# Local attention: one projection matmul per chunk for queries and keys of both images, their parts spread by DMA, and the value bias added by VectorE

## The chip, the cores and the metric

The program runs on one core of a Trainium2 chip. A core has TensorE (PE; its weight loads are listed as PEld), VectorE (DVE), ScalarE (ACT), GpSimd (POOL) and SyncE (SP), which here only issues DMAs. The metric is device microseconds of one execution; less is better.

## The reference, cut to what matters

The program computes four layers one after another on an image batch of 2 x 64 x 48 x 48 in float32. Only the first is touched: a local attention in which each pixel attends to the 7 x 7 window around it.

```python
def _L0_conv_ref(x, Wq, bq, Wk, bk, Wv, bv, gamma):
    B, C, H, W = (2, 64, 48, 48)
    CQ = 8
    VIEW = 7
    ...
    q = _conv1x1(x, Wq, bq).reshape(B, CQ, H * W)
    k = _unfold(_conv1x1(x, Wk, bk))
    v = _unfold(_conv1x1(x, Wv, bv))
    energy = jnp.einsum('bcp,bckp->bpk', q, k)
    attn = jax.nn.softmax(energy, axis=-1)
    out = jnp.einsum('bpk,bckp->bcp', attn, v).reshape(B, C, H, W)
    return gamma[0] * out + x
```

`_unfold` collects for each pixel its 49 neighbours, with zeros outside the image; zeros are put around the keys and values after their biases were added. The layers behind it are a full attention with a convolution (three passes), a channel attention with a feed-forward part, and a selective scan.

## The kernel before

Each layer is a stage, and a stage is a row of blocks; all engines meet at the end of a block. In a block each engine works through its own list of instructions in program order and waits on semaphores. The input stays in SBUF as `stream`: 128 partitions (channel of image 0, then of image 1) by 2,304 pixels. The stage `local_attention` has four blocks.

Block 1 loads and turns weights. VectorE clears tiles (L238, L240, and the padded keys `k`, L241). SP waits for the first five and issues nine loads (L215). When all have landed, VectorE copies the eight rows of the query and key weights and biases to three more groups of partitions (L245, twelve copies), TensorE transposes three weight tiles (L256) and VectorE copies them out of PSUM (L248). ScalarE copies the input into the padded tile `xpad` (L222).

Block 2 projects. There are 24 projections (`PROJ`): for each image, each of six chunks of 384 pixels, once for queries and once for keys. `project` (L305) is a matmul that contracts one image's 64 channels; since the weights stand in four groups of 32 columns, its 128 output rows hold the eight query (or key) rows four times. ScalarE adds the bias and rounds all four copies to the shorter type float32r (L333, L329). VectorE then overwrites two of the four groups with what the rounding lost (L346, and L342 twice): queries become (high, high, low, low), keys (high, low, high, low), and a matmul over all groups gives the product at full precision. PSUM banks 0 to 2 take turns, so projection n waits for VectorE's end on n - 3.

Between the projections `values` (L314, L315) makes the values with pixels on partitions: 27 tiles of 108 padded pixels (two rows of 54), three to a group. Each is a matmul over 128 channels of both images and a second one over a single row, `inside` (1 in the image, 0 in the padding), with the bias, which adds it only inside the image. A float32 matmul is two MATMUL instructions and two weight loads in the trace, a float32r one is one. VectorE copies each group to `vt` (L352). The order on TensorE is two projections, one group of values, and so on. GpSimd makes the mask and constants meanwhile.

Block 3 is the attention, 24 steps of two image rows each, both images in a step. GpSimd stages the step's queries in `qs` (L387, L392). TensorE turns the probabilities (L407), turns the step before's result (L422), computes the next step's scores against eight padded rows of keys (L401) and weighs the values (L414). VectorE copies the turned probabilities (L465), adds mask and negates with the maximum (L454), scales (L471) and adds to `stream` (L479); ScalarE does the exponential (L512). SP loads the later layers' weights (L526), 61 DMAs. Block 4 turns those weights.

Of the kernel before, what the change touches and what calls it, by code (L numbers as in the profile page):

```python
# [22 lines left out]
RC = 8  # L23
# [47 lines left out]
def program(nc, io, out):  # L71
    with ExitStack() as ctx:
# [5 lines left out]
        for name, width in (("wq0", P), ("wk0", P), ("wv0", P), ("w1dup", P), ("w2dup", P), ("w3dup", P), ("wqk2", 2 * P),  # L78
                            ("wp2", P), ("wv2", P), ("ones64", P), ("heads", P), ("ones16", P)):
            T[name] = sb(name, [P, width])  # L80
# [10 lines left out]
        for name in ("bq0", "bk0", "gamma0", "bc", "ln1w", "ln1b", "ln2w", "ln2b", "cb3", "bdt", "d3", "gng",  # L91
                     "gnb"):
            T[name] = sb(name, [P, 1])
        T["bv0"] = sb("bv0", [1, P])
# [67 lines left out]
def local_attention(nc, io, T, sem):  # L162
# [5 lines left out]
    with ExitStack() as ctx:  # L168
        def sb(name, shape, dt=F32):
# [3 lines left out]
        nat = {n: sb("nat_" + n, [P, P]) for n in ("wq0", "wk0", "wv0", "w1dup", "w2dup", "w3dup", "wq2", "wk2", "wp2")}  # L173
# [9 lines left out]
        GROUP = P // 4  # L183
# [5 lines left out]
        copied = sem("l0_weights_copied")  # L189
# [14 lines left out]
        zero_tiles = [nat["wq0"], nat["wk0"], T["bq0"], T["bk0"], nat["wv0"]]  # L204
        zero_later = [nat[n] for n in ("w3dup", "wq2", "wk2", "wp2")] + [T["wv2"]]
        grouped = [nat["wq0"], nat["wk0"], T["bq0"], T["bk0"]]
        turns = [(nat[n], T[n]) for n in ("wq0", "wk0", "wv0")]


        with nc.Block() as block:  # L210
# [24 lines left out]
            @block.vector  # L235
            def _(dve):
                for t in zero_tiles:
                    dve.memset(t[:], 0.0).then_inc(zeroed, 1)  # L238
                for t in zero_later:
                    dve.memset(t[:], 0.0)  # L240
                dve.memset(k[:].bitcast(F32), 0.0)  # L241
                dve.wait_ge(loaded, 16 * len(first))
                for t in grouped:
                    for j in range(1, 4):
                        dve.tensor_copy(t[j * GROUP:j * GROUP + CQ, :], t[0:CQ, :]).then_inc(copied, 1)  # L245
                for n, (_, dst) in enumerate(turns):
                    dve.wait_ge(turned, n + 1)
                    dve.tensor_copy(dst[:], PS[:, n, 0:P]).then_inc(evac, 1)  # L248

            @block.tensor  # L250
            def _(pe):
                pe.wait_ge(made, 1)
                pe.wait_ge(loaded, 16 * len(first))
                pe.wait_ge(copied, 3 * len(grouped))
                for n, (src, _) in enumerate(turns):
                    pe.transpose(PS[:, n, 0:P], src[:], ident[:]).then_inc(turned, 1)  # L256
# [9 lines left out]
        PROJ = [(b, c, w) for b in range(B) for c in range(NCH) for w in range(2)]  # L266

        with nc.Block() as block:
# [27 lines left out]
            def _(pe):  # L296
# [21 lines left out]
                for n in range(len(PROJ)):  # L318
                    project(n)
                    if n % 2 and n // 2 < NG:  # L320
                        values(n // 2)

            @block.scalar
            def _(act):
                for n, (b, c, w) in enumerate(PROJ):
                    act.wait_ge(qk_mm, n + 1)
                    ps, bias = PS[:, n % 3, 0:CH], T["bk0" if w else "bq0"]
                    if w:
                        act.activation(k[:, b, PAD + RC * c:PAD + RC * (c + 1), PAD:PAD + W],  # L329
                                       ps.rearrange("p (h w) -> p h w", w=W), ACT.Identity, bias=bias[:]  # L330
                                       ).then_inc(qk_hi, 1)
                    else:
                        act.activation(q[:, b, chunk(c)], ps, ACT.Identity, bias=bias[:]).then_inc(qk_hi, 1)  # L333

            @block.vector
            def _(dve):
                for n, (b, c, w) in enumerate(PROJ):
                    dve.wait_ge(qk_hi, n + 1)
                    if w:
                        for at in (slice(GROUP, 2 * GROUP), slice(3 * GROUP, 4 * GROUP)):  # L340
                            t = k[at, b, PAD + RC * c:PAD + RC * (c + 1), PAD:PAD + W]
                            ins = dve.scalar_tensor_tensor(t, PS[at, n % 3, 0:CH].rearrange("p (h w) -> p h w", w=W),  # L342
                                                           T["bk0"][at, :], t.bitcast(F32), ALU.add, ALU.subtract)
                    else:
                        t = q[2 * GROUP:P, b, chunk(c)]
                        ins = dve.scalar_tensor_tensor(t, PS[2 * GROUP:P, n % 3, 0:CH], T["bq0"][2 * GROUP:P, :],  # L346
                                                       t.bitcast(F32), ALU.add, ALU.subtract)
                    ins.then_inc(qk_lo, 1)
                    if n % 2 and n // 2 < NG:
                        g = n // 2  # L350
                        dve.wait_ge(v_mm, g + 1)
                        dve.tensor_copy(vt[:, g * GV:(g + 1) * GV, :],  # L352
                                        PS[0:KROWS, 4 + g % 2, 0:GV * P].rearrange("p (j c) -> p j c", c=P)
                                        ).then_inc(v_cp, 1)

        qs = sb("qs0", [P, B, 2, 64], F32R)
# [24 lines left out]
        with nc.Block() as block:  # L381
            @block.gpsimd
            def _(pool):
                pool.memset(qs[:].bitcast(F32), 0.0).then_inc(qs_zero, 1)
                pool.wait_ge(qs_zero, 1)
                for b in range(B):
                    pool.tensor_copy(qs[:, b, :, 0:W], q[:, b, 0:2 * W].rearrange("p (y x) -> p y x", x=W)  # L387
                                     ).then_inc(q_staged[b], 1)
                with pool.Fori(1, STEPS) as i:
                    for b in range(B):  # L390
                        pool.wait_ge(scored[b], i)
                        pool.tensor_copy(qs[:, b, :, 0:W],  # L392
                                         q[:, b, bass.ds(i * 2 * W, 2 * W)].rearrange("p (y x) -> p y x", x=W)
# [1462 lines left out]
```

## Time and profile before

| | us |
|---|---|
| three runs | 1863.41, 1879.52 (median), 2415.2 |
| the profiled execution | 1862.39 |
| its span, from the first to the last instruction | 1860.1 |
| block 2, from its first projection to VectorE's last operation | 12.62 to 85.49 |

A row of the timeline gives the start in us from the span's start, the length in us, the engine, the line of the kernel, the operation, the tiles (out<-in), the shape, how many instructions were merged into the row, and in brackets how long the engine had idled before the first of them and what ended that. A row of the windows gives busy us and, as (x...), the instructions of each engine in a stretch, the clock granted to TensorE (1.00 is full speed), the mean busy share of the 16 DMA engines and the rate at which they moved data. The profiled execution is one execution; sums here are made against its own time.

### The profile page before, as it was taken

What the parts mean: (1) busy time and instruction counts of PE and PEld (TensorE: products, weight loads), DVE (VectorE), ACT (ScalarE), POOL (GpSimd) and SP (SyncE); (2) the same over time, 40 slices, a digit from 0 to 9 for tenths busy, and PEclk for the clock granted to TensorE, in tenths of its full rate; (3) what the DMA queues carried; (4) which work ended last, traced back from release to release, by engine and by line L of the source; (5) the groups of instructions that cost most, each with busy time, mean ns of one, the idle gap of its engine ahead of it and who ended that gap; (6) DMA issues with size and microseconds to landing.
All of it is one profiled execution on the core that took longest, in us unless ns stands there. A gap on an engine that the chain in (4) does not pass through costs nothing. (4 is left out here: it accounts for less than half of the span.)

```text
span 1860.1 us, 22033 instructions
## 1 busy us (share of the span) xinstructions
PE 1578.2 (85%) x7225; PEld 1215.8 (65%) x7225; DVE 1325.7 (71%) x2030; ACT 1006.3 (54%) x1530; POOL 928.5 (50%) x712
## 2 busy tenths in 40 slices
PE   7999598998998999899899989957787747777776
PEld 4587467887898889789888988845333314444442
DVE  4488576776876777677667768543678469999996
ACT  1233246676767676666756767731311546555555
POOL 3010648766965885687487667600000005555553
PEclk9999578998999999899989989979789558999999
DMA  0010000000000000000000000000000000000000
GB/s 27 4 21 0 1 0 1 1 1 13 1 1 14 1 1 1 14 1 1 14 1 1 1 14 1 1 13 0 0 1 0 0 0 1 1 1 1 1 0 26
DMA packets 7292, 8.31 MB, mean 4 GB/s; under 512 B 5908, under 2 KB 6168, under 8 KB 6680
## 3 DMA queue, kind: packets, MB, share of 16 engines
q1 hardware_dynamic: 7048, 5.88, 1.4%
q8 instruction: 53, 0.87, 0.2%
q10 hardware_dynamic: 144, 1.18, 0.2%
q14 instruction: 47, 0.39, 0.1%
HBM read 2.33 MB, written 1.18 MB: 2 GB/s over the span
## 5 line engine op out<-in xcount | busy, mean ns | idle before, releaser
L1048 POOL TENSOR_TENSOR hsum<-hsum,hi 128x768 f32<-128x768 f32 x252 | 463.6, 1840 | 134.0 <-ACT hi L847 102.5
L957 DVE TENSOR_TENSOR lo<-PS,hi 128x768 fp32r<-128x768 f32 x324 | 308.3, 951 | 127.9 <-ACT hi L847 126.2
L942 DVE TENSOR_REDUCE kmx<-PS 128x1 f32<-128x512 f32 (+1 forms) x540 | 331.9, 631 | 39.7 <-PE PS L700 35.3
L837 ACT ACTIVATE PS<-PS 128x768 f32<-128x768 f32 x324 | 258.5, 798 | 77.4 <-PE PS L724 77.3
L847 ACT CAST hi<-PS 128x768 fp32r<-128x768 f32 x324 | 259.3, 800 | 10.0
L723 PE MATMUL PS<-q_hl,k_hh 128*128 128x384 f32 x648 | 239.0, 369 | 26.4 <-DVE lo L957 25.1
L1750 POOL TENSOR_TENSOR hc<-h,cs 128x768 f32<-128x768 f32 x96 | 175.5, 1828 | 127.1 <-DVE h L1711 118.0
L724 PE MATMUL PS<-q_hm,k_l 65*128 65x384 f32 x648 | 228.0, 352 | 0.0
L740 PE MATMUL PS<-hi,vw 128*128 128x384 f32 x648 | 226.9, 350 | 0.0
L741 PE MATMUL PS<-lo,vw 128*128 128x384 f32 x648 | 226.3, 349 | 0.0
L700 PE MATMUL PS<-k_hh,q_hl 128*128 128x512 f32 (+1 forms) x540 | 221.6, 414 | 3.9 <-DVE kmx L942 2.1
L1711 DVE TENSOR_TENSOR_SCAN h<-PS,last,dbx 128x768 f32<-128x768 f32 x96 | 174.3, 1816 | 7.3 <-ACT PS L1676 7.1
L1644 PE MATMUL PS<-hc,ident 128*128 128x384 f32 x384 | 151.3, 520 | 12.5 <-DVE yt L1716 10.8
L723 PEld LDWEIGHTS PS<-q_hl,k_hh 128*128 128x128 f32 x648 | 129.5, 200 | 45.7 <-DVE lo L957 35.7
L1676 ACT ACTIVATE PS<-dt,amat 128x768 f32<-128x768 f32 x96 | 87.0, 906 | 92.2 <-DVE h L1711 92.0
L741 PEld LDWEIGHTS PS<-lo,vw 128*128 128x128 f32 x648 | 128.0, 198 | 9.2
L724 PEld LDWEIGHTS PS<-q_hm,k_l 65*128 65x128 f32 x648 | 129.7, 200 | 3.8
L740 PEld LDWEIGHTS PS<-hi,vw 128*128 128x128 f32 x648 | 129.1, 199 | 0.2 <-DVE lo L957 0.2
L1626 PE MATMUL PS<-bc,hot_r 128*128 128x384 f32 x192 | 61.5, 403 | 78.8 <-DVE dbx L1700 58.6
L700 PEld LDWEIGHTS PS<-k_hh,q_hl 128*128 128x128 f32 x540 | 108.8, 202 | 24.6 <-DVE kmx L942 8.7
L1048 POOL TENSOR_TENSOR hsum<-hi 128x768 f32<-128x768 f32 x36 | 65.4, 1818 | 109.3 <-ACT hi L847 89.7
L1644 PEld LDWEIGHTS PS<-hc,ident 128*128 128x128 f32 x384 | 75.5, 202 | 44.3 <-issue 17.8
(317 smaller groups left out, 2805.4 us busy)
## 6 DMA issues: line engine op xcount, KB each, us to landing
y<-y SPq DMA_DIRECT2D x6, 576.0 KB, 4.5
stream<-in_x ACTq DMA_DIRECT2D x1, 1152.0 KB, 5.2
out<-res SPq DMA_DIRECT2D x3, 384.0 KB, 2.3
nat_conv<-in_L_conv_wc SPq DMA_DIRECT2D x2, 144.0 KB
nat_in<-in_L_conv_w_in SPq DMA_DIRECT2D x2, 64.0 KB
nat_out<-in_L_conv_w_out SPq DMA_DIRECT2D x2, 64.0 KB
win<-in_L_conv_W_in SPq DMA_DIRECT2D x2, 64.0 KB
brow<-in_L_conv_b SPq DMA_DIRECT2D x6, 0.2 KB
```

Of the source, the lines that this page charges most:

```text
L700: pe.matmul(PS[:, bank(("key", g, j)), 0:at.stop - at.start], q_hl[b][:, q], k_hh[b][:, at], start=True, stop=True).then_inc(S["kmm"], 1)
L723: pe.matmul(o, k_hh[b][:, t], q_hl[b][:, chunk(c)], start=True, stop=False)
L724: mm = pe.matmul(o, k_l1[b][:, t], q_hm[:, g % 2, :], start=False, stop=True)
L740: pe.matmul(PS[:, BANK_O, 0:CH], vt[b][:, at:at + P], hi[:, n % NHI, h, :], start=first, stop=last)
L741: mm = pe.matmul(PS[:, BANK_O + 1, 0:CH], vt[b][:, at + C:at + C + P], lo[:, n % NLO, h, :], start=first, stop=last)
L837: act.activation(ps, ps, ACT.Exp).then_inc(S["pos"], 1)
L847: act.copy(hi[:, n % NHI, :, :], PS[:, BANK_S[n % 2]:BANK_S[n % 2] + 2, 0:CH]).then_inc(S["hi"], 1)
L942: dve.tensor_reduce(kmx[:, g % 2, t, w:w + 1], PS[:, bank(("key", g, j)), 0:min(512, N - 512 * w)], AX.X, ALU.max).then_inc(S["kred"], 1)
L957: dve.tensor_tensor(lo[:, n % NLO, :, :], PS[:, BANK_S[n % 2]:BANK_S[n % 2] + 2, 0:CH], hi[:, n % NHI, :, :].bitcast(F32), ALU.subtract).t ...
L1048: pool.tensor_tensor(hsum[:, g % 2], before, hi[:, n % NHI].bitcast(F32), ALU.add).then_inc(S["acc"], 1)
L1644: mm = pe.matmul(PS[:, BANK_Y + j, 0:CH], ident[:], hc[:, s % NB, j * CH:(j + 1) * CH], start=(s == 0), stop=(s == DS - 1))
L1750: pool.tensor_tensor(hc[:, s % NB, :], h[:, s % NB, :], cs[:, s % NB, :], ALU.mult).then_inc(s_hc, 1)
```

## The change

Queries and keys of both images now come from one weight tile `wqk0` of 32 columns: eight query rows of image 0, of image 1, eight key rows of image 0, of image 1, with zeros for the channels of the other image. One matmul per chunk contracts all 128 channels and gives 32 rows; there are six. The bias stands in a column of 32 partitions. ScalarE writes the rounded high parts to `qk_h`, VectorE the low parts to `qk_l`, both padded, 32 partitions each. SP then spreads them: for each half of the padded rows, each image and each of four groups, one DMA from SBUF to SBUF for queries and one for keys, 32 in all, 8 partitions by 27 x 54 elements each. `q` and `k` now have 32 partitions (four groups of eight) instead of 128 (four groups of 32, of which eight rows each were not zero), so the scores contract 32 rows. `q` is padded now.

The values keep the second matmul with the bias only in the first and last of the nine groups. For the others a single bias tile `bvm` is made by one matmul from a tile that lies inside the image, copied out by ScalarE, and added by VectorE in the operation that copied before. All projections stand ahead of all values on TensorE.

In block 1 the query and key weights and biases are loaded straight to their places by eight small loads (two tiles are cleared ahead of them, not five), the twelve copies go, and two tiles are turned instead of three. VectorE clears `qk_h` and `qk_l` instead of `k`.

```diff
-        q = sb("q0", [P, B, N], F32R)
-        k = sb("k0", [P, B, WP, WP], F32R)
+        q = sb("q0", [4 * CQ, B, WP, WP], F32R)
+        k = sb("k0", [4 * CQ, B, WP, WP], F32R)
+        qk_h = sb("qk_h", [QK, WP, WP], F32R)
+        qk_l = sb("qk_l", [QK, WP, WP], F32R)
+        bvm = sb("bvm", [KROWS, P])
...
-        first = [(nat[n][0:CQ, :].rearrange("p (b c) -> p b c", b=B), io[src].unsqueeze(1).broadcast_to([CQ, B, C]))
-                 for n, src in (("wq0", "L0_conv_Wq"), ("wk0", "L0_conv_Wk"))]
-        first += [(T[n][0:CQ, :], io[src].unsqueeze(1)) for n, src in (("bq0", "L0_conv_bq"), ("bk0", "L0_conv_bk"))]
+        first = []
+        for w, (n, m) in enumerate((("L0_conv_Wq", "L0_conv_bq"), ("L0_conv_Wk", "L0_conv_bk"))):
+            for b in range(B):
+                at = slice((w * B + b) * CQ, (w * B + b + 1) * CQ)
+                first += [(nat["wqk0"][at, b * C:(b + 1) * C], io[n]), (T["bqk0"][at, :], io[m].unsqueeze(1))]
...
-        zero_tiles = [nat["wq0"], nat["wk0"], T["bq0"], T["bk0"], nat["wv0"]]
+        zero_tiles = [nat["wqk0"], nat["wv0"]]
...
-                dve.memset(k[:].bitcast(F32), 0.0)
-                dve.wait_ge(loaded, 16 * len(first))
-                for t in grouped:
-                    for j in range(1, 4):
-                        dve.tensor_copy(t[j * GROUP:j * GROUP + CQ, :], t[0:CQ, :]).then_inc(copied, 1)
+                for t in (qk_h, qk_l):
+                    dve.memset(t[:].bitcast(F32), 0.0)
...
-                def project(n):
-                    b, c, w = PROJ[n]
-                    h = slice(b * C, (b + 1) * C)
-                    if n >= 3:
-                        pe.wait_ge(qk_lo, n - 2)
-                    pe.matmul(PS[:, n % 3, 0:CH], T["wk0" if w else "wq0"][h, :], stream[h, chunk(c)], start=True,
-                              stop=True).then_inc(qk_mm, 1)
+                def project(c):
+                    if c >= 3:
+                        pe.wait_ge(qk_lo, c - 2)
+                    pe.matmul(PS[0:QK, c % 3, 0:CH], T["wqk0"][:], stream[:, chunk(c)], start=True, stop=True
+                              ).then_inc(qk_mm, 1)
...
-                        pe.matmul(o, xp[:, keys], T["wv0"][:], start=True, stop=False)
-                        mm = pe.matmul(o, ins[:, keys], T["bv0"][:], start=False, stop=True)
+                        mm = pe.matmul(o, xp[:, keys], T["wv0"][:], start=True, stop=g not in EDGE)
+                        if g in EDGE:
+                            mm = pe.matmul(o, ins[:, keys], T["bv0"][:], start=False, stop=True)
                     mm.then_inc(v_mm, 1)
...
+                for c in range(NCH):
+                    project(c)
+                pe.matmul(PS[0:KROWS, 6, 0:P], ins[:, INNER * KROWS:(INNER + 1) * KROWS], T["bv0"][:], start=True,
+                          stop=True).then_inc(bvm_mm, 1)
+                for g in range(NG):
+                    values(g)
...
+                    if g in EDGE:
+                        ins = dve.tensor_copy(o, ps)
                     else:
+                        ins = dve.tensor_tensor(o, ps, bvm[:].unsqueeze(1).broadcast_to([KROWS, GV, P]), ALU.add)
+                    ins.then_inc(v_cp, 1)
+
+            @block.sync
+            def _(sp):
+                for part, at in enumerate(HALF_ROWS):
+                    sp.wait_ge(qk_lo, NCH // 2 * (part + 1))
+                    for b in range(B):
+                        for j in range(4):
+                            g = slice(j * CQ, (j + 1) * CQ)
+                            sp.dma_start(q[g, b, at, :].bitcast(F32),
+                                         (qk_l if j >= 2 else qk_h)[b * CQ:(b + 1) * CQ, at, :].bitcast(F32)
+                                         ).then_inc(qk_in, 16)
+                            sp.dma_start(k[g, b, at, :].bitcast(F32),
+                                         (qk_l if j % 2 else qk_h)[(B + b) * CQ:(B + b + 1) * CQ, at, :].bitcast(F32)
+                                         ).then_inc(qk_in, 16)
+                sp.wait_ge(qk_in, 16 * len(HALF_ROWS) * B * 8)
...
-        qs = sb("qs0", [P, B, 2, 64], F32R)
+        qs = sb("qs0", [4 * CQ, B, 2, 64], F32R)
```

TensorE at the head of block 2 before: two projections (`wq`, `wk` with the pixels in `stream`), then a tile of values (`xpad`) and its bias (`inside`), the last two rows three times in a group.

```order
L295 UNCONDITIONAL_BRANCH
L305 MATMUL PS<-stream,wq 128x384
L305 MATMUL PS<-stream,wk 128x384
L314 MATMUL PS<-wv,xpad 108x128
L315 MATMUL PS<-bv,inside 108x128
```

TensorE at the same place now, up to the last group's first tile.

```order
L301 UNCONDITIONAL_BRANCH
L309 MATMUL PS<-stream,wqk 32x384 x6
L325 MATMUL PS<-bv,inside 108x128
L318 MATMUL PS<-wv,xpad 108x128
L320 MATMUL PS<-bv,inside 108x128
L318 MATMUL PS<-wv,xpad 108x128
L320 MATMUL PS<-bv,inside 108x128
L318 MATMUL PS<-wv,xpad 108x128
L320 MATMUL PS<-bv,inside 108x128
L318 MATMUL PS<-wv,xpad 108x128 x22
L320 MATMUL PS<-bv,inside 108x128
```

The 24 projections have become six at the front, and 22 value matmuls (the 21 of the inner groups and the first of the last group) stand in a row without a bias matmul between them.

SP before, from the end of block 1's loads to block 3: the branch rows are the ends and beginnings of blocks, and block 2 has nothing on SP.

```order
L215 DMA nat_wv<-in_L_conv_Wv 64x64 x2
L215 DMA bv<-in_L_conv_bv 1x64 x2
L215 DMA gamma<-in_L_conv_gamma 128x1
L210 UNCONDITIONAL_BRANCH
L523 UNCONDITIONAL_BRANCH
L526 DMA nat_w3dup<-in_L_conv_w 64x64 x2
```

SP now, from the last load of block 1 into block 2.

```order
L220 DMA gamma<-in_L_conv_gamma 128x1
L215 UNCONDITIONAL_BRANCH
L359 UNCONDITIONAL_BRANCH
L366 DMA q<-qk_h 8x1458
L369 DMA k<-qk_h 8x1458
L366 DMA q<-qk_h 8x1458
L369 DMA k<-qk_l 8x1458
L366 DMA q<-qk_l 8x1458
```

Block 2 now has 32 DMAs on SP, queries and keys in turn, each of 8 partitions by 1,458 elements, between block 1's loads and the 61 of block 3.

## Rows read from the trace of the kernel before

**Rows 1.** The page: the span, and the chain that ended last by engine.
```profile
span 1860.1 us, 22033 instructions
PE 1%; ACT 0%; DVE 0%; ACTq 0%; issue 0%
```

**Rows 2.** Windows: block 2, and the loop of block 3 from its second step.
```profile
core 0: us, PE busy (x) PEld busy (x) DVE busy (x) ACT busy (x) POOL busy (x), PEclk, DMA share, GB/s
12.60:85.50 72.90, 70.95 (x156) 37.60 (x156) 27.34 (x45) 14.03 (x24) 7.76 (x18) 1.00 0.00 0
97.20:181.20 84.00, 79.67 (x610) 69.67 (x610) 71.52 (x249) 31.20 (x88) 10.19 (x42) 1.00 0.06 10
```

**Rows 3.** Timeline of block 2: projections, a bias and a value tile, the end.
```profile
start us, us, engine line op out<-in xcount [idle before <-releaser]
...
12.62 1.61 PE L305 MATMUL PS<-stream,wq 64*128 64x384 f32 x2 [0.65 <-PEq L210]
...
14.89 0.62 DVE L346 SCALAR_TENSOR_TENSOR q<-PS,bq,q 64x384 fp32r<-64x384 f32 x1 [2.59 <-ACT q L333]
...
16.14 0.43 PEld L315 LDWEIGHTS PS<-bv,inside 1*108 1x108 f32 x2 [0.26 <-issue]
...
16.83 0.43 PEld L314 LDWEIGHTS PS<-wv,xpad 128*108 128x108 f32 x2 [0.26 <-issue]
...
75.64 0.56 DVE L352 COPY vt<-PS 108x384 f32<-108x384 f32 x1 [2.27 <-PE PS L315]
...
78.26 1.48 PE L305 MATMUL PS<-stream,wq 64*128 64x384 f32 x2
...
79.54 1.48 PE L305 MATMUL PS<-stream,wk 64*128 64x384 f32 x2
...
84.24 1.25 DVE L342 SCALAR_TENSOR_TENSOR k<-PS,bk,k 32x384 fp32r<-32x384 f32 x2 [0.65 <-ACT k L329]
```

**Rows 4.** Timeline of block 3: weight loads of the probabilities' transposes.
```profile
88.81 1.54 PEld L407 LDWEIGHTS PS<-ident,prob 128*108 128x108 f32 x8 [1.83 <-ACT prob L512]
...
94.37 1.71 PEld L407 LDWEIGHTS PS<-ident,prob 128*108 128x108 f32 x8
...
102.60 0.40 PEld L407 LDWEIGHTS PS<-ident,prob 128*108 128x108 f32 x4 [0.24 <-ACT prob L512]
...
106.29 0.40 PEld L407 LDWEIGHTS PS<-ident,prob 128*108 128x108 f32 x4 [0.27 <-ACT prob L512]
```

**Rows 5.** Timeline of block 1: SP's loads, VectorE's copies, the first transpose.
```profile
1.40 0.40 SPq L215 DMA_DIRECT2D nat_wq<-in_L_conv_Wq  x1
...
2.86 1.20 SPq L215 DMA_DIRECT2D nat_wv<-in_L_conv_Wv  x2
...
5.16 0.36 SPq L215 DMA_DIRECT2D gamma<-in_L_conv_gamma  x1
...
8.17 0.98 DVE L245 COPY nat_wq<-nat_wq 8x128 f32<-8x128 f32 x3
...
11.10 0.45 PE L256 MATMUL PS<-ident,nat_wq 128*128 128x128 f32 x1 [11.10 <-DVE bk L245]
```

**Rows 6.** Windows: the y copy inside SBUF (64 partitions), the input's load (128 partitions).
```profile
434.50:437.20 2.70, 0.00 (x0) 0.00 (x0) 0.75 (x1) 2.66 (x5) 0.00 (x0) 0.65 1.03 218
3.00:5.00 2.00, 0.00 (x0) 0.00 (x0) 1.77 (x1) 0.91 (x1) 2.00 (x2) 1.00 1.00 424
```

**Rows 7.** DMA issues: queue, count, size of each, median us from issue to landing.
```profile
y<-y SPq DMA_DIRECT2D x6, 576.0 KB, 4.5
...
out<-res SPq DMA_DIRECT2D x3, 384.0 KB, 2.3
```

**Rows 8.** Timeline of SP in block 3: the first and the last of 61 loads.
```profile
85.77 1.11 SPq L526 DMA_DIRECT2D nat_w3dup<-in_L_conv_w  x2
...
118.41 1.38 SPq L526 DMA_DIRECT2D slopes<-in_L_conv_a  x3
```

**Rows 9.** Waits of SP: line, what for, us in total, times, longest.
```profile
SPq L381 <- DMA slopes<-in_L_conv_a: 2.9, 1, 2.9
```

More of the change, by code:

```diff
@@ L172, in local_attention @@
         PS, ident, stream = T["PS"], T["ident"], T["stream"]
-        nat = {n: sb("nat_" + n, [P, P]) for n in ("wq0", "wk0", "wv0", "w1dup", "w2dup", "w3dup", "wq2", "wk2", "wp2")}
+        QK = 2 * B * CQ
+        nat = {n: sb("nat_" + n, [P, P]) for n in ("wv0", "w1dup", "w2dup", "w3dup", "wq2", "wk2", "wp2")}
+        nat["wqk0"] = sb("nat_wqk0", [QK, P])
         nat["w_in"] = sb("nat_in", [P, NH, P])
@@ L188, in local_attention @@
         loaded = sem("l0_weights_loaded")
-        copied = sem("l0_weights_copied")
         turned = sem("l0_weights_turned")
@@ L253, in _ @@
                 pe.wait_ge(loaded, 16 * len(first))
-                pe.wait_ge(copied, 3 * len(grouped))
-                for n, (src, _) in enumerate(turns):
-                    pe.transpose(PS[:, n, 0:P], src[:], ident[:]).then_inc(turned, 1)
+                for n, (src, _, rows_in) in enumerate(turns):
+                    pe.transpose(PS[:, n, 0:rows_in], src[:], ident[0:rows_in, 0:rows_in]).then_inc(turned, 1)
         qk_mm = sem("l0_qk_mm")
@@ L264, in local_attention @@
         NG = NKT0 // GV
-        PROJ = [(b, c, w) for b in range(B) for c in range(NCH) for w in range(2)]
+        EDGE = (0, NG - 1)
+        INNER = 2
+        qk_in = sem("l0_qk_spread")
+        bvm_mm = sem("l0_bias_mm")
+        bvm_cp = sem("l0_bias_copied")
+        HALF_ROWS = (slice(0, PAD + H // 2), slice(PAD + H // 2, WP))
         with nc.Block() as block:
@@ L323, in _ @@
+                pe.matmul(PS[0:KROWS, 6, 0:P], ins[:, INNER * KROWS:(INNER + 1) * KROWS], T["bv0"][:], start=True,
+                          stop=True).then_inc(bvm_mm, 1)
+                for g in range(NG):
+                    values(g)
             @block.scalar
             def _(act):
[L325 to L333, printed above, removed]
+                for c in range(NCH):
+                    act.wait_ge(qk_mm, c + 1)
+                    act.activation(qk_h[:, PAD + RC * c:PAD + RC * (c + 1), PAD:PAD + W],
+                                   PS[0:QK, c % 3, 0:CH].rearrange("p (h w) -> p h w", w=W), ACT.Identity,
+                                   bias=T["bqk0"][:]).then_inc(qk_hi, 1)
@@ L335, in _ @@
+                act.wait_ge(bvm_mm, 1)
+                act.copy(bvm[:], PS[0:KROWS, 6, 0:P]).then_inc(bvm_cp, 1)
             @block.vector
             def _(dve):
[L337 to L343, printed above, removed]
-                    else:
[L345 to L354, printed above, removed]
@@ L356, in local_attention @@
-        qs = sb("qs0", [P, B, 2, 64], F32R)
+                for c in range(NCH):
+                    dve.wait_ge(qk_hi, c + 1)
+                    at = (slice(0, QK), slice(PAD + RC * c, PAD + RC * (c + 1)), slice(PAD, PAD + W))
+                    dve.scalar_tensor_tensor(qk_l[at], PS[0:QK, c % 3, 0:CH].rearrange("p (h w) -> p h w", w=W),
+                                             T["bqk0"][:], qk_h[at].bitcast(F32), ALU.add, ALU.subtract
+                                             ).then_inc(qk_lo, 1)
@@ new lines, in _ @@
+                dve.wait_ge(bvm_cp, 1)
+                for g in range(NG):
+                    dve.wait_ge(v_mm, g + 1)
+                    o = vt[:, g * GV:(g + 1) * GV, :]
+                    ps = PS[0:KROWS, 4 + g % 2, 0:GV * P].rearrange("p (j c) -> p j c", c=P)
+                    if g in EDGE:
+                        ins = dve.tensor_copy(o, ps)
+                    else:
+                        ins = dve.tensor_tensor(o, ps, bvm[:].unsqueeze(1).broadcast_to([KROWS, GV, P]), ALU.add)
+                    ins.then_inc(v_cp, 1)
```

22 lines of the change are left out of this document (9 added, 13 removed).

## Prediction

> **What bounds the kernel now.** I read the span first: 1860.1 us [rows 1], 2.3 us less than the 1862.39 us of the profiled execution it belongs to. The chain that ended last covers 1% of it [rows 1], so it does not reach back to the stage that the change touches, and I left it. I then cut the span by blocks and asked for each engine's busy time [rows 2]. The change lies in the loads at the start, in block 2 and in block 3's loop. In block 2, from the first projection at 12.6 us to the end of the last VectorE operation at 85.49 us (84.24 + 1.25) [rows 3], TensorE is busy 70.95 us of 72.9, VectorE 27.34, ScalarE 14.03, the DMA engines nothing: TensorE alone sets its length. The reader should next see the shape of that block in the timeline [rows 3]. One projection chunk takes 1.28 us (78.26 to 79.54); one matmul of values takes 0.69 us (16.14 to 16.83), as does one matmul of bias, though the bias has a single row of contraction. In front of each such change of rows the weight load waits 0.26 us for nothing but issue [rows 3].
>
> The granted clock needs care. Its column reads 1.00 until 181 us [rows 2], but eight weight loads of transposes take 1.71 us at 94.37 and four of the same take 0.40 us at 102.60 [rows 4]: 0.21 against 0.10 us each. By those durations TensorE is at its 1.2 GHz level through the whole of block 2, and at 2.4 GHz from about 97 us. I go by the durations.
>
> **The change part by part.**
>
> The start. Two tiles are cleared ahead of the first load in place of five, so SP begins about 0.2 us earlier than 1.40, at 1.2. Thirteen loads are issued in place of nine: eight small ones at (2.86 - 1.40) / 4 = 0.37 us, 2.9 us, then the five that stay, 2.66 us (2.86 to 5.52) [rows 5]; SP is done at 6.8 instead of 5.52. The loads had landed by 8.17, when VectorE goes on [rows 5], so landing takes at most 2.65 us: 9.45 us. What goes is twelve small VectorE copies between 8.17 and the transposes at 11.10. From there to the first projection at 12.62 [rows 3, 5] were 1.52 us; with one transpose and copy less (0.21 us) I take 1.3. The clearing of the two new 32-partition tiles has as many elements per partition as that of the old k, ends near 8 us and stays hidden behind the loads; without that cover the same wait would only move to VectorE. First projection: 9.45 + 0.05 + 1.3 = 10.8 us, 1.8 earlier.
>
> TensorE in block 2. Before: 24 projections and 27 pairs of value and bias. After: 6 projections of 1.28 us, as the columns streamed are the same 384: 7.7. One bias tile: 0.7. The six value tiles of the two edge groups keep their bias matmul: 6 x 1.38 = 8.3. The 21 inner ones follow each other with equal rows, so the 0.26 us of waiting goes and I take 0.69 - 0.26 = 0.43 us each, twice the 0.21 us of the transposes, which also follow without a change [rows 4]: 9.0. Sum 25.7; were they to stay at 0.69, 31.2. Behind the last matmul come 0.2 us and one VectorE operation of 0.56 [rows 3]: 0.8. VectorE adds the bias tile in the operation that copied before; two PSUM banks keep that beside TensorE. ScalarE and VectorE fall from 24 and 45 operations to 7 and 15. The TensorE branch ends at 10.8 + 25.7 + 0.8 = 37.3 us.
>
> The spread, which is new. The first chunk's low part is done 2.89 us after its projection starts (12.62 to 14.89 + 0.62) [rows 3], the third's 2 x 1.28 later: SP's first wait opens at 10.8 + 2.89 + 2.56 = 16.25. Then it issues 32 copies from SBUF to SBUF, each 8 partitions of 27 x 54 x 4 = 5,832 B. The second wait, for the sixth chunk, opens 3.84 us later, while SP still issues the first sixteen; nothing else is queued on SP until the block's end, and all engines meet there behind the last landing. No row shows a copy of 8 partitions, so I bound it. From below: SP's issue pace of 0.37 us [rows 5], with the transfers wholly overlapped. From above: the y copy, the only one from SBUF to SBUF, moves 64 partitions of 9,216 B in 2.7 us at 218 GB/s [rows 6], half the 424 GB/s of the input's 128 partitions; if a partition's pace is the limit, 5,832 B take 1.7 us, and 32 in a row 55. I take half of the upper end, 0.82 us: the queue takes a new copy every 0.37 us and neighbours in it read other partitions, so I count on two in flight. That is 26.2 us, and in addition the 1.8 us by which the y copy's landing, 4.5 us, exceeds its transfer [rows 6, 7]. The DMA branch ends at 16.25 + 26.2 + 1.8 = 44.25 us. It is the later one by 7 us: the stall that goes from TensorE comes back, smaller, as a wait for the copies.
>
> The Trainium skill speaks against this change here: SBUF — State Buffer, "Door 1: The DMA port swizzle", says that bandwidth follows the ports that the partitions reach, and by its formula 8 neighbouring partitions reach 2 of 16 ports at some 27.2 GB/s each. An estimate from that page: 46,656 B over 54.4 GB/s is 0.86 us a copy, 27.5 us for all if they serialise, and 1822.5 us for the kernel, 1.3 above my sum. The y copy agrees as far as it goes: on the page 64 partitions reach 8 ports, some 218 GB/s, and the row shows 218 [rows 6].
>
> The loop. The gap from the block's end to the next one's first instruction (85.49 to 85.77) [rows 3, 8] stays. In each of 24 steps the two score matmuls now contract 32 rows instead of 128; columns and passes are equal, so their own time stays. But their neighbours contract 108 and 128, so two changes of rows come into each step. At the 1.2 GHz level such a change costs 0.26 us [rows 3]; at 2.4 I take half, 0.26 for two. Ahead of each step's transposes TensorE's weight load already waits 0.24 to 0.27 us for ScalarE's exponential [rows 4], which covers this: cost 0, or with nothing halved (0.52 - 0.25) x 24 = 6.5 us. GpSimd's staging of queries has as many elements per partition as before. Two cold steps at the loop's start (5.56 us from 88.81 to 94.37 against 3.69 from 102.60 to 106.29 [rows 4]) I leave as they are; were TensorE at 2.4 GHz already, up to 3.7 us would go. Everything behind the loop is the same code, moved forward.
>
> **Sum.** Block 2 ends at 44.25 instead of 85.49: 41.2 us less. 1862.4 - 41.2 = 1821.2 us, 2.2% less. The three runs shown are 1863.41, 1879.52 and 2415.2; I forecast against the profiled execution, 1 us below the fastest of them and 17 below their median.
>
> **The rivals.**
>
> A. The copies overlap better and TensorE is the bound. At SP's pace they end at 16.25 + 32 x 0.37 + 1.8 = 29.9 us, ahead of 37.3: 48.2 us saved, 1814. If TensorE also rises to 2.4 GHz in this block, now without one-row matmuls, its branch about halves, the copies end it at 29.9, and with a warm loop start the end is 1862.4 - 55.6 - 3.7 = 1803. For it: the copies touch four groups of partitions. Against: 70.95 busy us of 72.9 did not raise the clock before [rows 2, 4].
>
> B. The copies go by a partition's pace. At 1.7 us each they end at 16.25 + 54.4 + 1.8 = 72.5 us; 13.0 us are saved: 1849. For it: half the partitions moved half the bytes in a microsecond [rows 6]. Against: the queue keeps several copies in flight.
>
> C. Slower than before: each copy waits for the landing of the one ahead. At the 2.3 us of the output's stores, the shorter landing shown [rows 7], the last lands at 16.25 + 73.6 = 89.9: 1867; at the y copy's 4.5 us, 160.3: 1937. It decides from (85.49 - 16.25) / 32 = 2.16 us a copy, and is 2% slower from 3.3. Against it: the 61 later loads were issued in 34 us (85.77 to 119.79), and SP then waited only 2.9 us for the last [rows 8, 9], so loads do not wait for each other.
>
> D. The clock stays at 1.2 GHz in the loop, whose scores now use a quarter of the rows: 22 steps x 1.87 = 41 us back, 1862. For it: block 2, with its contractions of 64 rows and of one, was never fast [rows 4]. Against: scores are a small part of a step.
>
> E. The row changes in the loop cost their upper price: 1828.
>
> **How the numbers follow.** Forecast (copies at 0.6 to 1.0 us, 1814 to 1827): 0.52. A 0.20, B 0.17, D 0.05, C 0.03, E 0.03. The line of 2% (37.2 us, at 1825.2), about what a measurement of this kernel can tell from no change, is met by copies of 0.94 us, inside the forecast's band; I put 0.42 of its 0.52 on the faster side. Faster: 0.42 + 0.20 = 0.62. Within 2%: 0.10 + 0.17 + 0.05 + 0.03 = 0.35. Slower: 0.03. The range runs from A's warm end, 1803, nearly to B's end, 1848, leaving out C, D and what disturbed the two slower runs shown.
>
> **What would show it.** Right: the spread's 32 copies landing 0.6 to 1.0 us apart, the last near 44 us, TensorE done some 7 us ahead of it; inner value matmuls 0.43 us apart; loop steps of 3.69 us. Wrong: the block ending with VectorE's last addition (A), copies 1.6 us or more apart (B, C), transposes at 0.21 us past the loop's third step (D), steps of 3.9 us (E), or value matmuls still at 0.69.

## The result, and the profile after

The changed kernel takes 1891.22 us (median of 20 runs, 1874.34 to 1899.52) beside 1871.45 for the kernel before (20 runs): a ratio of 1.0099, 95% interval 1.0071 to 1.0128. A ratio is taken over the runs within 1.5% of the shortest of their kernel, so it leaves out one run of the kernel before (2415.2 us) here, and three of eight and one of ten in two experiments below. The change is about 1% slower, where 2.2% faster was forecast. Block 2, which the change is about, became shorter than forecast. The loop behind it became longer by more.

The page of the changed kernel's profiled execution (1892.27 us) gives its span and the granted clock in 40 slices, in tenths:

```profile
span 1890.5 us, 21855 instructions
...
PEclk7555658998999899899989989978879657999999
```

The second to fourth slices (47 to 189 us) read 5: half speed, 1.2 GHz. Compare the timeline of block 2 with [rows 3]:

```profile
10.02 6.16 PE L309 MATMUL PS<-stream,wqk 128*32 128x384 f32 x12 [0.65 <-PEq L215]
...
13.84 0.17 PEld L309 LDWEIGHTS PS<-stream,wqk 128*32 128x32 f32 x1 [0.47 <-issue]
...
14.36 0.11 PEld L309 LDWEIGHTS PS<-stream,wqk 128*32 128x32 f32 x1 [0.34 <-DVE qk_l L345]
...
15.32 0.74 SPq L366 DMA_DIRECT2D q<-qk_h  x1
...
16.51 0.47 PE L318 MATMUL PS<-wv,xpad 128*108 128x128 f32 x2
...
16.91 0.46 PE L320 MATMUL PS<-bv,inside 1*108 1x128 f32 x2
...
18.89 5.93 PE L318 MATMUL PS<-wv,xpad 128*108 128x128 f32 x44
...
26.84 0.56 DVE L354 COPY vt<-PS 108x384 f32<-108x384 f32 x1 [1.78 <-PE PS L320]
...
36.17 0.62 SPq L369 DMA_DIRECT2D k<-qk_l  x1
39.52 1.16 SPq L545 DMA_DIRECT2D nat_w3dup<-in_L_conv_w  x2
```

In the middle of the projections weight loads fall from 0.17 to 0.11 us: TensorE has risen to 2.4 GHz, at about 14.2 us. The 44 inner value instructions take 5.93 us, 0.13 each. All engines are done with the block's arithmetic at 27.40 (26.84 + 0.56). SP goes on issuing copies, one every 0.67 us ((36.17 - 15.32) / 31), and then waits for the last landing, as its row in the waits shows (line, what for, us in total, times, longest):

```profile
SPq L274 <- DMA k<-qk_l: 2.3, 1, 2.3
```

Block 3 begins at 39.52 instead of 85.77 [rows 8]: 46.3 us earlier. Next the weight loads of two steps of its loop, which answer to [rows 4], and the windows, which answer to [rows 2]:

```profile
48.70 1.71 PEld L426 LDWEIGHTS PS<-ident,prob 128*108 128x108 f32 x8
...
50.96 0.50 PEld L420 LDWEIGHTS PS<-k,qs 32*128 32x128 f32 x2 [0.33 <-issue]
51.98 3.49 PEld L433 LDWEIGHTS PS<-vt,probT 108*128 108x128 f32 x16 [0.52 <-issue]
55.23 1.71 PEld L426 LDWEIGHTS PS<-ident,prob 128*108 128x108 f32 x8
```

```profile
100.00:140.00 40.00, 40.00 (x167) 34.92 (x167) 20.39 (x67) 8.50 (x24) 3.08 (x12) 0.50 0.00 0
...
180.00:198.00 18.00, 17.18 (x80) 15.04 (x78) 9.64 (x31) 2.83 (x8) 0.51 (x2) 0.58 0.00 0
```

A step takes 6.53 us (48.70 to 55.23), and the clock stays at 0.50 until the last 3 us of the loop (180 to 198 at 0.58 on average). Before, the loop's first step took 5.56 us and a step from 102.60 on 3.69 [rows 4]; the first step is shorter than a later one at the same clock, because it has no result of a step before to turn. The scores' weight load now waits 0.33 us, and that of the weighing behind it 0.52, for nothing but issue; and ahead of the transposes there is no wait for ScalarE any more, the one that was to cover this. Where the loop ends is seen from the first instruction of block 4 and from the first matmul of the full attention, here in the kernel before and then in the changed one:

```profile
181.22 0.30 PE L545 MATMUL PS<-ident,nat_w1dup 128*128 128x128 f32 x1 [0.68 <-PEq L381]
...
202.36 0.66 PE L794 MATMUL PS<-ones_r,bias_r 128*128 128x384 f32 x1 [15.22 <-DVE x_hl L935]
```

```profile
198.25 0.30 PE L564 MATMUL PS<-ident,nat_w1dup 128*128 128x128 f32 x1 [0.69 <-PEq L399]
...
219.49 0.66 PE L813 MATMUL PS<-ones_r,bias_r 128*128 128x384 f32 x1 [15.34 <-DVE x_hl L954]
```

From block 3's first load to block 4 went 95.45 us before (85.77 to 181.22) and go 158.73 now (39.52 to 198.25): 63.3 more. With 46.3 less in front, block 4 starts 17.0 us later and the full attention 17.1 later. The ratio makes 18.5, so the loss that it shows lies in the loop. The spans of these two executions differ by more, 30.4 us (1860.1 and 1890.5); the other 13.3 lie behind the start of the full attention, in code that is the same in both.

### The profile page after: what moved, and what is told of

It reads as the page before. It is cut to its first block and busy times, and to the rows that moved or that the text cites. A ratio compares the mean times of both kernels' runs of the same rounds, so it can differ in the third digit from the quotient of the medians.

```text
span 1890.5 us, 21855 instructions
## 1 busy us (share of the span) xinstructions
PE 1601.7 (85%) x7148; PEld 1256.5 (66%) x7148; DVE 1309.1 (69%) x1985; ACT 995.4 (53%) x1513; POOL 927.9 (49%) x712
## 5 line engine op out<-in xcount | busy, mean ns | idle before, releaser
L1663 PE MATMUL PS<-hc,ident 128*128 128x384 f32 x384 | 151.5, 521 | 12.5 <-DVE yt L1735 10.8
```

Of the source, the lines that this page charges most:

```text
L1663: mm = pe.matmul(PS[:, BANK_Y + j, 0:CH], ident[:], hc[:, s % NB, j * CH:(j + 1) * CH], start=(s == 0), stop=(s == DS - 1))
```

## The experiments

**Theory:** the scores over 32 rows, between neighbours of 108 and 128, make the weight loads wait twice a step, and a loop with these waits does not rise to 2.4 GHz. **Rivals:** the 12 us in which TensorE idles while the copies land (27 to 39) let the clock fall, and the loop starts too cold to rise; or it is the fewer rows, not the changes, that keep it down; or the spread itself costs the loop something.

**Scores over 128 rows again.** The keys and staged queries get 128 partitions, 96 of which hold zeros (GpSimd clears them in block 2); all else is as in the changed kernel.

```diff
-        k = sb("k0", [4 * CQ, B, WP, WP], F32R)
+        k = sb("k0", [128, B, WP, WP], F32R)
...
-        qs = sb("qs0", [4 * CQ, B, 2, 64], F32R)
+        qs = sb("qs0", [128, B, 2, 64], F32R)
...
+                pool.memset(k[32:64].bitcast(F32), 0.0).then_inc(k_zero, 1)
+                pool.wait_ge(k_zero, 1)
+                pool.memset(k[64:128].bitcast(F32), 0.0).then_inc(k_zero, 1)
+                pool.wait_ge(k_zero, 2)
...
```

> The changed kernel, but the scores contract 128 rows again: keys and staged queries have 96 more partitions, all zero; everything else as changed. Theory S (the scores over 32 rows hold the loop at 1.2 GHz): the loop rises to 2.4 GHz within two or three steps, steps of 3.69 us, block 3 some 60 us shorter than in the changed kernel, about 1820 to 1830 us in all. Theory I (the 13 us without matmuls ahead of the loop, or the end of block 2, hold it): the loop stays at 1.2 GHz, steps of 5.6 to 6.5 us, about 1870 to 1890 us.

Measured: 1831.61 us, ratio 0.9787 (0.9712 to 0.9861). The weight loads and windows of its loop:

```profile
44.09 0.55 PEld L425 LDWEIGHTS PS<-k,qs 128*128 128x128 f32 x2
44.67 3.68 PEld L438 LDWEIGHTS PS<-vt,probT 108*128 108x128 f32 x16
48.12 1.71 PEld L431 LDWEIGHTS PS<-ident,prob 128*108 128x108 f32 x8
...
56.54 0.40 PEld L431 LDWEIGHTS PS<-ident,prob 128*108 128x108 f32 x4 [0.24 <-ACT prob L536]
...
60.23 0.40 PEld L431 LDWEIGHTS PS<-ident,prob 128*108 128x108 f32 x4 [0.28 <-ACT prob L536]
```

```profile
50.00:60.00 10.00, 9.87 (x75) 8.97 (x73) 8.64 (x32) 3.44 (x10) 1.45 (x6) 0.93 0.19 43
```

No weight load waits for issue at the scores. The loop starts cold behind the same idle stretch, rises at 51.4 (1.4 us at half speed make the 0.93 of 50 to 60) and goes on in 3.69 us steps; block 4 starts at 135.21, 46.0 earlier than before, nearly the whole saving of block 2. So the rows of the scores decide, not the idle stretch and not the spread.

**The kernel before with scores over 32 rows.** Block 2 is untouched, and the scores contract partitions 0 to 31 only (that leaves out three of the four partial products).

```diff
-                        pe.matmul(PS[:, b, 0:WIN * WP], qs[:, b].rearrange("p y x -> p (y x)"), kf[:, b, at],
+                        pe.matmul(PS[:, b, 0:WIN * WP], qs[0:32, b].rearrange("p y x -> p (y x)"), kf[0:32, b, at],
```

> The kernel before, with one edit: the scores contract only partitions 0 to 31, which leaves the products with low parts out of the scores. Block 2 stays as it was and runs straight into the loop. Theory S: the loop stays at 1.2 GHz, steps of 6.54 us as in the changed kernel, block 3 63 us longer, about 1925 to 1935 us. Theory I: the loop rises as before, steps near 3.7 us, 1862 to 1875 us.

Measured: 1936.29 us, ratio 1.0366 (1.0285 to 1.0447). Its weight loads, from the same 88.81 as in [rows 4]:

```profile
90.69 0.50 PEld L401 LDWEIGHTS PS<-k,qs 32*128 32x128 f32 x2 [0.35 <-issue]
91.70 3.49 PEld L414 LDWEIGHTS PS<-vt,probT 108*128 108x128 f32 x16 [0.52 <-issue]
94.96 1.71 PEld L407 LDWEIGHTS PS<-ident,prob 128*108 128x108 f32 x8
...
101.50 1.71 PEld L407 LDWEIGHTS PS<-ident,prob 128*108 128x108 f32 x8
```

Steps of 6.54 us to the end, and block 4 at 246.11 instead of 181.22: 64.9 us from this one edit. With the run above it is shown from both sides that the rows of the scores cause the loss.

**The idle stretch filled.** The changed kernel, with 72 more value matmuls behind the values, into a PSUM bank that nothing reads in this block, until the copies have landed and some 4 us beyond (block 3 starts at 43.67).

```diff
                 for g in range(NG):
                     values(g)
+                for n in range(72):
+                    pe.matmul(PS[0:KROWS, 7, 0:P], xp[:, 5 * KROWS:6 * KROWS], T["wv0"][:], start=True, stop=True)
```

> The changed kernel with 72 more value matmuls (results unused) at the end of TensorE's block 2, so that TensorE is busy until the copies have landed. Theory I: the loop starts at 2.4 GHz and stays there, steps of 3.7 to 3.9 us, about 1820 us. Theory S: the clock falls in the loop's first steps and stays down, steps of 6.54 us, time as the changed kernel's within 5 us (1875 to 1900); the steps ahead of the fall show what the changes of rows cost at 2.4 GHz.

Measured: 1902.22 us, ratio 1.0174 (1.0094 to 1.0254). Its windows:

```profile
15.00:46.00 31.00, 29.10 (x219) 24.84 (x217) 8.22 (x16) 2.24 (x5) 5.01 (x16) 1.00 0.34 50
46.00:60.00 14.00, 13.57 (x57) 11.87 (x58) 6.84 (x23) 3.94 (x12) 1.03 (x4) 0.52 0.18 44
60.00:100.00 40.00, 40.00 (x167) 34.91 (x166) 20.67 (x67) 8.50 (x24) 3.12 (x12) 0.50 0.08 12
```

TensorE enters the loop at full speed and falls within its first step, at about 46.5 (46 to 60 at 0.52), and stays down. The first rival falls again, from the other side.

**How many rows: 64 and 65.** The same edit as with 128 rows, with 64 and with 65 partitions.

> As the one with 128 rows, but keys and staged queries have 65 partitions (33 of them zero). It parts two readings of theory S: if the count of rows holds the clock down, 65 rows should do much as 32 do and the loop stay at 1.2 GHz for long (1870 to 1890 us); if it is the wait that a change between 32 rows and the neighbours' 108 or 128 brings (weight loads of the scores waiting 0.33 us), and this wait is absent at 65 rows, the loop rises within three steps, about 1820 to 1830 us.

> As the one with 65 rows, but one row fewer: 64 partitions of keys and staged queries, 32 of them zero. If the wait at a change of rows holds the loop down, and 64 rows bring it as 32 do (block 2 of the kernel before has it between 64 and 128 rows), the weight loads of the scores wait some 0.33 us again, the loop stays at 1.2 GHz and the time is 1870 to 1900 us. If the number of rows decides and 65 is enough, 64 should be all but the same: loop up within three steps, 1825 to 1835 us.

With 65 rows: 1828.41 us, ratio 0.9777 (0.9698 to 0.9855). With 64: 1889.89 us, ratio 1.0110 (1.0076 to 1.0144). Two weight loads of each, 65 first:

```profile
44.17 0.55 PEld L425 LDWEIGHTS PS<-k,qs 65*128 65x128 f32 x2
44.75 3.68 PEld L438 LDWEIGHTS PS<-vt,probT 108*128 108x128 f32 x16
```

```profile
43.99 0.50 PEld L423 LDWEIGHTS PS<-k,qs 64*128 64x128 f32 x2 [0.34 <-issue]
45.00 3.49 PEld L436 LDWEIGHTS PS<-vt,probT 108*128 108x128 f32 x16 [0.51 <-issue]
```

One row more, and the two waits are gone, the steps are 3.69 us instead of 6.54, and block 4 starts at 135.51 instead of 199.41. 65 rows are as good as 128, 64 as bad as 32: it is not the count of rows at work that decides, but on which side of the boundary between 64 and 65 they lie, and on the lower side the weight loads wait at the change between the two classes of rows. These two runs do not part the change itself from the smaller class.

**A change of rows without fewer rows.** The kernel with 128 rows, and in each step ahead of the scores one more matmul of 8 columns (its product is not used): over one row, or, as a control, over 128.

```diff
+                    pe.matmul(PS[0:KROWS, 7, 0:8], inside[:].rearrange("p h w -> p (h w)")[:, 0:KROWS], T["bv0"][:, 0:8], start=True, stop=True)
                     for b in range(B):
                         pe.wait_ge(q_staged[b], i + 2)
```

> The scores contract 128 rows (zeros in 96), and ahead of each step's scores one more matmul, its result unused, contracts a single row over 8 columns: it brings two changes of rows into each step, with the scores themselves at 128 rows. If the changes hold the clock down, the loop stays at 1.2 GHz with steps of 6.2 to 6.6 us and the time is 1870 to 1900 us. If the few rows of the scores hold it down, the loop rises within three steps and the time is that of the 128 row run, about 1830, plus at most 24 x 0.5 us.

> The control to the one with a single extra row: the extra matmul, its result unused, contracts 128 rows over the same 8 columns, so nothing changes its rows. Both readings: the loop rises within three steps, steps of 3.7 to 3.9 us, about 1830 to 1836 us. If it stays at 1.2 GHz all the same, the extra instruction and not the change of rows is the cause in its twin.

Over one row: 1849.77 us, ratio 0.9864 (0.9813 to 0.9914), its eight runs spread from 1831.78 to 1876.36, the profiled one being among the three longest (1866.15). Control: 1823.86 us, ratio 0.9753 (0.9654 to 0.9853) from two runs. One step and two windows of the first, and one window of the control:

```profile
77.97 0.43 PEld L457 LDWEIGHTS PS<-bv,inside 1*108 1x108 f32 x2 [0.33 <-issue]
78.43 0.50 PEld L425 LDWEIGHTS PS<-k,qs 128*128 128x128 f32 x2
```

```profile
100.00:120.00 20.00, 20.00 (x90) 18.75 (x90) 10.22 (x34) 4.25 (x12) 1.47 (x7) 0.51 0.00 0
120.00:160.00 40.00, 39.98 (x314) 35.95 (x313) 33.62 (x119) 15.60 (x44) 4.81 (x21) 1.00 0.00 0
```

```profile
40.00:60.00 20.00, 18.42 (x89) 17.66 (x90) 10.98 (x35) 5.50 (x15) 2.52 (x10) 0.54 0.15 34
```

The extra matmul as such does not keep the loop down: the control rises at 58.4, 7 us later than without it, and then takes 3.69 us a step. With one row the profiled execution stays at 1.2 GHz until 119.6 and then rises. There is one wait a step here (0.33 us), not two. So in this execution a change of rows delays the rise by far, with the scores at 128 rows, but does not forbid it. Once the clock is up, a step with the change takes 3.73 us (two take 7.47, from 128.61 to 136.08): at 2.4 GHz the wait for ScalarE covers nearly all of it. In the shortest runs, as short as those with 128 rows alone, the delay cannot be long; that it differs between executions would explain the spread, and the mean granted clock of the runs falls with their length, from 0.878 in the shortest to 0.854 in the longest. That two changes a step, and not the smaller class of the scores, hold the changed kernel's loop down to its end is likely by this run and not shown.

**Two queues for the copies.** 65 rows, and the keys' sixteen copies issued by ScalarE's queue, the queries' by SP's.

```diff
-                            sp.dma_start(k[g, b, at, :].bitcast(F32),
...
+                            act.dma_start(k[j * CQ:(j + 1) * CQ, b, at, :].bitcast(F32),
```

> The changed kernel with 65 rows for the scores, and the 16 copies of keys issued by ScalarE's queue instead of SP's. If SP's issue (0.67 us a copy, 32 of them) is what paced the spread, the last copy is issued near 26 instead of 37 us and block 2 ends 7 to 9 us earlier, at about 30 us: 1819 to 1822 us against 1828 with one queue. If the copies themselves are at their rate, the end moves by less than 3 us.

Measured: 1828.12 us, ratio 0.9773 (0.9713 to 0.9834), the same as with one queue. SP's rows, the first and the last pair of copies and the start of block 3, and a window of the loop:

```profile
15.39 1.46 SPq L380 DMA_DIRECT2D q<-qk_h  x2
...
26.32 1.51 SPq L380 DMA_DIRECT2D q<-qk_l  x2
34.32 1.16 SPq L556 DMA_DIRECT2D nat_w3dup<-in_L_conv_w  x2
```

```profile
50.00:60.00 10.00, 9.87 (x73) 9.05 (x72) 8.53 (x29) 2.84 (x8) 1.45 (x6) 0.90 0.16 35
```

Block 3 starts 5.2 us earlier (34.32 instead of 39.52), less than the 7 to 9 expected: each queue now needs more for a copy (SP 0.78 us), ScalarE's issues its last one at 30.15 only, and the end is a landing. In the loop TensorE rises at 52.0, as with one queue, so it takes one step more at 1.2 GHz, and block 4 starts 3.3 us earlier only (132.18 instead of 135.51).

**The value bias alone.** The kernel before, with nothing changed but the bias of the values, which VectorE adds in the inner groups as in the change.

```diff
...
-                        pe.matmul(o, xp[:, keys], T["wv0"][:], start=True, stop=False)
-                        mm = pe.matmul(o, ins[:, keys], T["bv0"][:], start=False, stop=True)
+                        mm = pe.matmul(o, xp[:, keys], T["wv0"][:], start=True, stop=g not in EDGE)
+                        if g in EDGE:
+                            mm = pe.matmul(o, ins[:, keys], T["bv0"][:], start=False, stop=True)
...
```

> The kernel before with the value bias alone moved to VectorE: seven inner groups of values have one bias tile between them in place of 21 one-row matmuls; projections, keys, queries and the loop stay as before. By the row changes at 1.2 GHz each inner group falls from 3 x 1.38 to 0.69 + 2 x 0.43 us: 7 x 2.59 - 0.69 for the bias tile = 17.4 us less in block 2. If the loop, whose scores keep 128 rows, goes as before, the whole saving arrives: about 1854 against a before of 1871, ratio 0.990 to 0.992, block 4 starting near 164 instead of 181. Rival 1: TensorE rises to 2.4 GHz in this block already, as it does in the changed kernel: block 2 shortens by 30 us or more. Rival 2: the first clock event of the loop stays at its place on the time axis, so that a loop that starts 17 us earlier stays at 1.2 GHz longer, and 5 us or more are given back (ratio 0.994 or above).

Measured: 1861.13 us beside 1867.84, ratio 0.9942 (0.9906 to 0.9979). An inner group on TensorE and the first scores:

```profile
23.12 1.61 PE L319 MATMUL PS<-wv,xpad 128*108 128x128 f32 x6
24.67 1.65 PE L310 MATMUL PS<-stream,wq 64*128 64x384 f32 x2
...
69.00 1.09 PE L416 MATMUL PS<-k,qs 128*128 128x432 f32 x2 [2.89 <-POOL qs L402]
```

An inner group takes 1.55 us (23.12 to 24.67), as worked out, and the first scores' weight load begins at 68.99, 17.5 us earlier than the 86.47 of the run with scores over 32 rows, whose block 2 is that of before: the sum by changes of rows holds to 0.1 us while the block stays at 1.2 GHz. So some 17 of the 46 us come from the bias, and what is left, some 29, from the earlier start (2.6), the joint projections and the rise of the clock that came with them. Block 4 starts 19.0 us earlier (162.21), so the second rival, a rise at a fixed time, falls. But the ratio is worth only 10.8 us. The profiled execution, the longest of the ten (1869.73), loses 3.6 us in a longer wait for VectorE ahead of the full attention, and the first copy of `y` there starts only 9.9 us earlier (423.63 instead of 433.51); where the rest went is not settled.

**65 rows, two queues, and the idle stretch filled** with 36 value matmuls that nothing reads.

> The changed kernel with scores over 65 rows, the keys' copies on ScalarE's queue, and 36 extra value matmuls (written to a PSUM bank that nothing reads) behind block 2's values, so that TensorE is busy at 2.4 GHz until the copies have landed near 36 us. Theory: the loop that changes rows pulls the clock down or holds it down; without the changes a loop that starts at 2.4 GHz stays there, its transposes start 3.69 us apart from the first step, and block 4 starts near 128 us (132.18 with the cold start); ratio 0.975. Rival: the loop's start itself, with its waits for VectorE and ScalarE, brings the clock down whatever the rows: the first steps take 5.56 us again, the clock rises only near 52 us and block 4 starts at 132 or later, ratio 0.977 to 0.98.

Measured: 1823.15 us, ratio 0.9771 (0.9710 to 0.9831). Its windows, and weight loads of the loop's first steps:

```profile
27.00:37.00 10.00, 8.45 (x74) 7.95 (x72) 0.99 (x4) 0.01 (x1) 3.31 (x12) 1.00 0.25 52
37.00:40.00 3.00, 2.21 (x10) 2.18 (x11) 1.39 (x4) 1.38 (x4) 0.00 (x0) 0.61 0.13 26
...
50.00:60.00 10.00, 10.00 (x55) 9.88 (x54) 6.37 (x22) 2.47 (x7) 1.03 (x4) 0.59 0.18 41
```

```profile
37.79 1.54 PEld L439 LDWEIGHTS PS<-ident,prob 128*108 128x108 f32 x8 [1.68 <-ACT prob L544]
...
43.36 1.71 PEld L439 LDWEIGHTS PS<-ident,prob 128*108 128x108 f32 x8
45.06 0.23 PEld L454 LDWEIGHTS PS<-ident,att 128*128 128x128 f32 x1
...
49.30 1.71 PEld L439 LDWEIGHTS PS<-ident,prob 128*108 128x108 f32 x8
```

The rival is right. TensorE enters the loop at 2.4 GHz and falls at 37.7 all the same, with 65 rows, and rises again only at 58.2. So the changes of rows are not needed to bring the clock down, as part of the theory had it. It falls in the loop's first step, at the end of the 1.68 us in which the first transposes wait for the chain through VectorE and ScalarE; that this wait brings it down is argued, not tested. What the scores over 32 or 64 rows do is keep it down. The weight loads also give the length of a whole step at 1.2 GHz without a change of rows: 5.94 us (43.36 to 49.30), with the turning of the step before's result (45.06); the first step, which has none, takes 5.57 (37.79 to 43.36).

| kernel | ratio to before (95%) | step of the loop | block 4 starts |
|---|---|---|---|
| before | 1 | 3.69 after the rise | 181.22 |
| changed, 32 rows | 1.0099 (1.0071 to 1.0128) | 6.54 | 198.25 |
| changed, 64 rows | 1.0110 (1.0076 to 1.0144) | 6.54 | 199.41 |
| changed, 65 rows | 0.9777 (0.9698 to 0.9855) | 3.69 after the rise | 135.51 |
| changed, 128 rows | 0.9787 (0.9712 to 0.9861) | 3.69 after the rise | 135.21 |
| 65 rows, two queues | 0.9773 (0.9713 to 0.9834) | 3.69 after the rise | 132.18 |
| before, 32 rows | 1.0366 (1.0285 to 1.0447) | 6.54 | 246.11 |

The versions with 65 and 128 rows beat both kernels, the one before by about 2.2% (1.4 to 3.0 by the intervals), which is the size that was forecast for the change.

## Why the prediction was wrong

**The start: right.** The first projection began at 10.02 (10.8 forecast); the small loads were issued every 0.33 us instead of 0.37, and the loads landed sooner than bounded.

**TensorE in block 2: too slow a forecast.** Its branch ended at 27.40 instead of 37.3. The inner value matmul was taken at 0.43 us and took 0.27 (5.93 / 22), because the clock rose inside the block, which only rival A had. A change of rows at 2.4 GHz cost half of the 0.26 us, as taken: a value or bias tile with a change lasts 0.40 (16.51 to 16.91), without one 0.27.

**The spread: right in kind, too dear.** The copies bound the block, the later branch by 12 us. The term was 0.82 us a copy, and it measured 0.67; last landing 39.1 instead of 44.25. The lower bound of 0.37 us was taken from loads and was no price for these copies: one lasts 0.62 us on SP's queue. The Trainium skill's page SBUF — State Buffer ("Door 1: The DMA port swizzle") gave an estimate of 0.86 us a copy if they serialise; 0.67 is below it, and the 32 took 23.8 us from the first issue to the last landing where the estimate gave 27.5, so the run contradicts the copies going one by one at the page's rate.

**The loop: the step that failed.** The prediction put its cost at 0, the two changes "covered" by TensorE's wait for ScalarE, and the clock as before; rival D, the clock staying at 1.2 GHz, got a chance of 0.05. Three things were wrong in it. First, scores over 32 rows keep the loop at 1.2 GHz, which the two runs on the rows of the scores show from both sides; this is most of the loss. Secondly, the cover exists only at 2.4 GHz: at 1.2 there is no wait ahead of the transposes, as the row at 94.37 of [rows 4] has it already, so the two changes are paid for there, 0.60 us a step (6.54 against 5.94), close to the 0.52 that the prediction had for them uncovered. Thirdly, D's price of 41 us was too low. It is 22 steps x 1.87, and 1.87 comes from the 5.56 us of [rows 4], the loop's first step, which has no result to turn. A later step at 1.2 GHz takes 5.94, which is 2.25 more than 3.69: 22 x 2.25 = 49.5, and with 24 x 0.60 = 14.4 for the changes 63.9; measured were 63.3.

The argument against D was that scores are a small part of a step. With 64 and with 65 rows their share is nearly the same, so it is not what counted; the waits on either side of them go with the loss. The argument for D was in the profile: a block 2 that was busy 70.95 us of 72.9 at 1.2 GHz [rows 2, 4], with changes of rows all through. By the runs with 64 and 65 rows, its projections of 64 rows and its biases of one count as changes beside values of 128; and the kernel with the value bias alone, which keeps the projections' changes, stays at 1.2 GHz in that block too (1.55 us for an inner group, which is 0.69 with a change and twice 0.43 without). The Trainium skill (TensorE: Matmul & The Clock Gate, section "Why this matters for your kernels") says that a single matmul with K = 32 takes the same time as one with K = 128. The runs agree for the matmul as such: at 1.2 GHz the first two scores take 1.08 us together with 32 rows (40.21 in the changed kernel) and 1.09 with 128 (69.00 in the kernel with the value bias alone). In the stream that they stand in, the 32 rows cost 0.60 us a step all the same, and the clock.

**Rivals.** A was right on TensorE and on the clock within block 2, and wrong on the copies; B and C didn't happen, and E's upper price of the changes, 6.5 us, was passed (14.4). D happened, at a chance of 0.05 and a price too low, and so C's side, slower, came true by D's mechanism.

**What stays open.** Why a TensorE that is busy 40.00 of 40 us in the records, with two waits of 0.33 and 0.52 us a step at its weight loads, is granted half the clock, and why one change a step with scores over 128 rows only delays the rise, where scores over 32 or 64 rows hold it down for the whole loop.

## What to carry to other kernels

A contraction made smaller is not free of cost in a stream of larger ones: look at the weight loads on either side of it for waits that end on "issue", and see whether its two operands can be filled up with zeros to the neighbours' class of rows. Here 65 rows were enough and brought back nearly the whole gain (block 4 45.7 us earlier, of 46.3). Time a stage by the clock that it will run at: ask which of its covers exist at 2.4 GHz only, price the loop at both levels before the change is called hidden, and take a step's length from one that has all its parts.

## What the runs showed that was not expected

- The boundary lies between 64 and 65 rows: scores over 64 rows between neighbours of 108 and 128 wait 0.34 and 0.51 us, over 65 not at all.
- Filling the idle stretch ahead of a loop with matmuls did not carry 2.4 GHz into it, neither with 32 rows (falls at about 46.5) nor with 65 (falls at 37.7, rises at 58.2; without the filling it rose at 52.0).
- The clock column reads 1.00 ahead of the first change in a record, whatever the clock is: the kernel before with 32 rows reads so from 97.2 to 245.0, through its loop of 6.54 us steps, as [rows 2] did for block 2. Durations of one kind of instruction tell the level.
